# First attention: TensorE's order within a unit written out anew, search 15 tiles ahead, parts loaded one pair further ahead

### Which function is being tuned?

```python
def _L0_attn_ref(x, ln_scale, ln_bias, wq, wk, wv):
    bs, sl, fdim = x.shape                      # 2, 1024, 128
    h, hd = (NUM_HEADS, HIDDEN_DIM // NUM_HEADS)    # 16, 8
    xn = _layernorm(x, ln_scale, ln_bias)
    q = (xn @ wq).reshape(bs, sl, h, hd).transpose(0, 2, 1, 3)
    k = (xn @ wk).reshape(bs, sl, h, hd).transpose(0, 2, 1, 3)
    v = (xn @ wv).reshape(bs, sl, h, hd).transpose(0, 2, 1, 3)
    scores = jnp.einsum('bhid,bhjd->bhij', q, k)
    probs = jax.nn.softmax(scores / jnp.sqrt(jnp.float32(HIDDEN_DIM)), axis=-1)
    out = jnp.einsum('bhij,bhjd->bhid', probs, v)
    out = out.transpose(0, 2, 1, 3).reshape(bs, sl, -1) + xn
    return out
```

### What does the change do?

Three things are changed. `LEAD`, the number of search tiles given before the first score, goes from 12 to 15 (the second argument of the ring's order in every unit follows from it). The loop over key tiles in TensorE's block is replaced by `unit_of`, which writes out the order of the 16 scores, the ten events of the ring and the four groups of a unit; the order of the events within the ring changes with it, for VectorE too. And the loads of the parts of a pair into its stack are issued one pair earlier (three halves of a pair in the first unit, then one in each unit as before). ScalarE's loop is written in another form with the same instructions in the same order.

```diff
@@
-LEAD = TILES + 4
-FOLD_AT = 6
+LEAD = 2 * TILES - 1
...
-def ring_of_step(u, k):
-
-    m = TILES * u + k + LEAD
-    if m < TILES * UNITS0:
-        yield "search", m
-    if k == LEAD - TILES and u + 1 < UNITS0:
-        yield "turn", u + 1
-    if k == FOLD_AT and u >= 1:
-        yield "fold", u - 1
+RING_OF_UNIT = ("search",) * 5 + ("turn", "search", "fold", "search", "search")
+
+
+def ring_of_unit(u):
+
+    m = TILES * u + LEAD
+    for what in RING_OF_UNIT:
+        if what == "search":
+            yield ("search", m) if m < TILES * UNITS0 else None
+            m += 1
+        if what == "turn":
+            yield ("turn", u + 1) if u + 1 < UNITS0 else None
+        if what == "fold":
+            yield ("fold", u - 1) if u >= 1 else None
@@
-                    pair, x = u // 2 + 2, u % 2
-                    if pair < NPAIR:
-                        if pair >= STACKS:
-                            sp.wait_ge(score_ready, (pair - STACKS + 1) * 2 * 2 * TB)
-                        if pair == NPAIR // B and x == 0:
-                            sp.wait_ge(parts_out[1], 16 * 2)
-                        load_head(pair, x)
+                    for n in range(3) if u == 0 else (u + 2,):
+                        pair, x = n // 2 + 2, n % 2
+                        if pair < NPAIR:
+                            if pair >= STACKS and x == 0:
+                                sp.wait_ge(score_ready, (pair - STACKS + 1) * 2 * 2 * TB)
+                            if pair == NPAIR // B and x == 0:
+                                sp.wait_ge(parts_out[1], 16 * 2)
+                            load_head(pair, x)
@@
+                def unit_of(u):
+
+
+                    scores = iter(range(2 * TB * u, 2 * TB * (u + 1)))
+                    ring = ring_of_unit(u)
+
+                    def next_scores(count):
+                        for _ in range(count):
+                            score(next(scores))
+
+                    def next_place():
+                        event = next(ring)
+                        if event is not None:
+                            give_ring(event)
+
+                    next_scores(1)
+                    next_place()
+                    next_scores(2)
+                    next_place()
+                    next_scores(1)
+                    if u >= 1:
+                        use(u - 1, GROUPS - 1)
+                    next_scores(1)
+                    next_place()
+                    next_scores(1)
+                    next_place()
+                    next_scores(2)
+                    use(u, 0)
+                    next_place()
+                    next_scores(3)
+                    next_place()
+                    use(u, 1)
+                    next_place()
+                    next_scores(2)
+                    next_place()
+                    next_scores(1)
+                    next_place()
+                    next_scores(2)
+                    next_place()
+                    use(u, 2)
@@
                 for u in range(UNITS0):
-                    for k in range(TB):
-                        for x in range(2):
-                            score(u, k, x)
-                        for event in ring_of_step(u, k):
-                            give_ring(event)
-                        if k == 1 and u >= 1:
-                            use(u - 1, GROUPS - 1)
-                        if k % 2 == 1 and k >= 3:
-                            use(u, (k - 3) // 2)
+                    unit_of(u)
                 use(UNITS0 - 1, GROUPS - 1)
                 give_ring(("fold", UNITS0 - 1))
```

More of the change, by code:

```diff
@@ L147, in ring_uses @@
     for u in range(UNITS0):
-        for k in range(TB):
-            yield from ring_of_step(u, k)
+        yield from filter(None, ring_of_unit(u))
     yield "fold", UNITS0 - 1
@@ L499, in _ @@
                 mid(7)
[L501 to L505, removed]
-                        for x in range(2):
-                            e = 2 * (u * TB + k) + x
-                            act.wait_ge(score_ready, e + 1)
-                            act.activation(probs[:, k % PROBS, x, :], score_bank[e % SCORES][:, :], ACT.Exp, scale=SCALE0).then_inc(prob_ready, 1)
-                        if k == 1 and u >= 1:
-                            take(u - 1)
+                for step in range(UNITS0 * TB):
+                    u, k = divmod(step, TB)
+                    if step >= PROBS and step % 2 == 0:
+                        done = (step - PROBS) // 2 + 1
+                        act.wait_ge(used, done)
+                    for x in range(2):
+                        e = 2 * step + x
+                        act.wait_ge(score_ready, e + 1)
+                        act.activation(probs[:, step % PROBS, x, :], score_bank[e % SCORES][:, :], ACT.Exp, scale=SCALE0).then_inc(prob_ready, 1)
+                    if k == 1 and u >= 1:
+                        take(u - 1)
                 take(UNITS0 - 1)
@@ L569, in give_ring, with score @@
                         fold_heads(n, place)
-                def score(u, k, x):
+                def score(e):
+                    step, x = divmod(e, 2)
+                    u, k = divmod(step, TB)
                     pair, half = divmod(u, 2)
-                    rows, e = slice(x * ROW, x * ROW + NST + 2), 2 * (u * TB + k) + x
+                    rows = slice(x * ROW, x * ROW + NST + 2)
                     if k == 0 and x == 0:
                         pe.wait_ge(shift_in[u % 2], 32 * (u // 2 + 1))
-                    if u == 0 and k == 0:
+                    if e == 0:
                         pe.wait_ge(v_out, NCH)
```

### What did one profiled run look like?

The page is one execution under the profiler, slowest core; times in us unless marked ns, Lnnn a source line. Parts: engine busy times, 40 slices in busy tenths (PEclk is TensorE's granted clock), DMA queues, the critical chain, the costliest instruction groups (busy, mean ns, idle before and its releaser), DMA issues. The chain is left out here.

```text
span 1114.7 us, 16176 instructions
## 1 busy us (share of the span) xinstructions
PE 969.4 (87%) x5608; PEld 549.5 (49%) x5608; DVE 728.9 (65%) x1443; ACT 629.0 (56%) x1253; POOL 331.9 (30%) x361
## 2 busy tenths in 40 slices
PE   4698888888988985887589999999999999578998
PEld 2222222222222222522467676767677676466997
DVE  6888888888888883424645454545454554565776
ACT  3267777777777775322345546555565554344665
POOL 4600000000000000000665748493756740221222
PEclk9689999999999998689789999999999999797999
DMA  3320000000000001000000000000000000200000
GB/s 66 142 91 15 22 17 15 21 17 15 20 18 16 20 4 24 4 0 14 1 1 10 1 4 4 10 1 6 11 1 1 5 2 1 77 1 1 11 16 15
DMA packets 22745, 20.02 MB, mean 18 GB/s; under 512 B 5064, under 2 KB 17328, under 8 KB 22664
## 3 DMA queue, kind: packets, MB, share of 16 engines
q1 hardware_dynamic: 22664, 18.99, 5.8%
HBM read 14.26 MB, written 4.59 MB: 17 GB/s over the span
## 5 line engine op out<-in xcount | busy, mean ns | idle before, releaser
L400 DVE TENSOR_REDUCE halves<-max_bank 128x2 f32<-128x1024 f32 x256 | 309.9, 1224 | 40.8 <-PE max_bank L542 32.9
L509 ACT ACTIVATE probs<-score_bank 128x512 f32<-128x512 f32 x512 | 267.5, 602 | 108.6 <-PE score_bank L580 108.5
L1390 PE MATMUL a_sum<-a_turned,a_v 128*128 128x512 f32 (+3 forms) x384 | 158.5, 500 | 0.8 <-ACT a_headsT L1319 0.6
L1145 ACT ACTIVATE a_probs<-a_scores,a_lowest 128x896 f32<-128x896 f32 (+7 forms) x128 | 94.9, 741 | 112.4 <-DVE a_lowest L1140 111.9
L580 PE MATMUL score_bank<-q_stack,k_stack 50*128 50x512 bf16 x512 | 133.8, 392 | 27.4 <-ACT probs L509 24.6
L593 PE MATMUL summed<-probs,v_tile 128*32 128x512 f32 x1024 | 138.1, 612 | 0.2 <-ACT probs L509 0.2
L542 PE MATMUL max_bank<-k_stack,q_stack 48*128 48x512 bf16 x512 | 115.2, 393 | 19.4 <-DVE halves L400 19.2
L580 PEld LDWEIGHTS score_bank<-q_stack,k_stack 50*128 50x128 bf16 x512 | 33.7, 93 | 187.0 <-ACT probs L509 141.0
L1140 DVE TENSOR_REDUCE a_lowest<-a_scores 128x1 f32<-128x896 f32 (+7 forms) x128 | 96.2, 755 | 40.6 <-PE a_scores L1134 40.1
L338 POOL COPY v_tile<-values 128x128 f32<-128x128 f32 x16 | 4.7, 296 | 338.8 <-PE summed L593 338.1
L1381 PE MATMUL a_turn<-identity,a_probs 128*128 128x128 f32 x576 | 96.4, 277 | 4.9 <-ACT a_probs L1145 4.9
(11 more groups left out here) (260 smaller groups left out, 1585.9 us busy)
## 6 DMA issues: line engine op xcount, KB each, us to landing
rope<-in_rope SPq DMA_DIRECT2D x1, 2048.0 KB, 8.0
m_w<-in_L_ffn_mlp_w SPq DMA_DIRECT2D x8, 256.0 KB, 4.5
q_parts<-l_q_parts SPq DMA_DIRECT2D x2, 768.0 KB, 4.9
k_parts<-l_k_parts SPq DMA_DIRECT2D x2, 768.0 KB, 6.3
q_stack<-q_parts SPq DMA_DIRECT2D x30, 48.0 KB
k_stack<-k_parts SPq DMA_DIRECT2D x30, 48.0 KB
x<-in_L_attn_x SPq DMA_DIRECT2D x2, 512.0 KB, 4.1
q_stack<-shift SPq DMA_DIRECT2D x64, 2.0 KB
```

What stands on the lines that cost most here:

```text
L400: dve.reduce_max(halves[:, u % 2, half, :].rearrange("p (x t) -> p x t", x=2)[:, :, qt], max_bank[place % RING][:, :, :], AX_X).then_inc(f ...
L509: act.activation(probs[:, k % PROBS, x, :], score_bank[e % SCORES][:, :], ACT.Exp, scale=SCALE0).then_inc(prob_ready, 1)
L1145: act.activation(probs[:, k % 2, c, 0:row_width(n)], scores[n % 2][:, 0:row_width(n)], ACT.Exp, bias=lowest[:, n % 8:n % 8 + 1], accum_out ...
L1390: pe.matmul(sum_bank[:, skipped(k, j):CH], v[:, BLOCKS[k][0], j, :], turned[:, m % SLOTS, skipped(k, j):CH], start=(j == 0), stop=(TURNED_ ...
```

### How long did it take before?

| what | before |
|---|---|
| time, median of 3 runs | 1109.62 us (1108.86 to 1113.43) |
| time of the profiled execution | 1116.44 us |
| its span | 1114.7 us |
| TensorE busy | 969.4 us, 87% |
| VectorE busy | 728.9 us, 65% |
| ScalarE busy | 629.0 us, 56% |
| GpSimd busy | 331.9 us, 30% |
| VectorE's reductions over search tiles (L400) | 256, 1224 ns each, 309.9 us; 40.8 us idle before them |
| exponentials (L509) | 512, 602 ns each, 267.5 us; 108.6 us idle before them |

### What did the forecast say?

The prediction took VectorE to bound the first attention: about 24 us of its idle time saved, 3 us added at the end, so -21 us to 1088.5 us, between 1079 and 1103; chance of faster 0.83.

### What happened to the run time?

The kernel now needs 2.9% less time.

The changed kernel took 1078.64 us (median of 4 runs, 1074.13 to 1081.86), the kernel before beside it 1110.08 us (4 runs). The ratio, taken over all these runs, is 0.9709, with a 95% interval of 0.9667 to 0.9751; the medians differ by 31.4 us.

The account below looks back on a forecast made before the run.

Parts of the forecast that it names:

- VectorE sets the pace there, and the clock isn't at stake: First attention: VectorE busy 35.63 of 40 us, ScalarE 29.57; clock at its upper level (1.00), so no clock gain.
- About 24 of the 27.3 us of VectorE's idle time ahead of search tiles go, and that is the gain: First attention: VectorE idles 88 times for search matmuls, 27.3 us in all; about 24 us expected to go.
- At most 0.1 us is left of each gap: First attention, about three gaps of 0.31 us per unit: search issued 0.23 us sooner leaves at most 0.1 us each.
- The gap comes from a search tile that stands behind group and score pair, and a tile directly behind the group closes it: TensorE, first attention: new order puts a ring place directly behind three of four groups, one score before it behind the fourth.
- Three tiles more of scores at the end cost 3.1 us: After the last reduction: search 15 tiles ahead instead of 12 leaves six more exponentials, an estimated 3.1 us.
- The earlier loads only guard the deeper search: Loads of parts, first attention: issued earlier only to guard the deeper search, adding no busy time.
- Slower, 1125 us, if single scores no longer run beside their partner: First attention: seven unpaired scores add 1.6 us per unit against 0.85 gained, about 1125 us; chance of slower 0.06.

### Why was the prediction right in its direction and too small in its size?

The forecast was 1088.5 us, 21 us less than before; 1078.64 us were measured, 31.4 us less and 0.4 us below the range of 1079 to 1103 us. The main cause of the measured outcome is TensorE's new order within a unit, above all in its second half: with the order alone the kernel took 1073.9 us against 1112.17 us, 38.3 us less, and a unit of the first attention 10.68 us instead of 11.98 us. The deeper search and the earlier loads took some of it back. That the time came so near to the range is in part luck: the gain of the order was put too low and the cost of depth and loads too low as well, and the two errors work against each other.

- **VectorE sets the pace there, and the clock isn't at stake.** Right. VectorE went from 35.63 to 38.73 busy us of 40, at a granted clock of 1.00 both times.
- **About 24 of the 27.3 us of VectorE's idle time ahead of search tiles go, and that is the gain.** This is the step that failed, in its size: the order alone brought 38.3 us. The listed waits were close to the forecast (20.0 us of them went, apart from one wait near the start), but they are not all that is lost. Of the 1.31 us that a unit became shorter from the kernel before to the changed one, the gaps are 0.72 (three of 0.31 us before, one of 0.21 after). Another 0.44 are in the reductions: the eight of a unit took 9.77 us before (2.49 + 4 x 1.23 + 2.36) and 9.33 us after (3.49 + 1.23 + 4.61). One of them takes 1.22 us either way, but where several find their input ready, the next begins before the last has ended: four in 4.61 us begin 1.13 us apart. A search tile that comes 0.1 us too late costs this overlap, and no row of waits shows it; a listed wait of 0.31 us stands for 0.41 us. Most of the remaining 0.15 us lies behind the joining of a unit's maxima, where the next reduction began 0.28 us after the join's start before (251.53 to 251.81) and 0.08 us after it in the changed kernel (257.18 to 257.26).
- **At most 0.1 us is left of each gap.** Wrong in the changed kernel, where 30 gaps of 0.24 us were left. Nor do the prediction's numbers fit each other: 88 gaps of up to 0.1 us would leave up to 8.8 us, and it took 3.3 us.
- **The gap comes from a search tile that stands behind group and score pair, and a tile directly behind the group closes it.** Too narrow. The new order was also misread: the tile stands directly behind two of the four groups and one score behind the other two, not three and one. With the tile first in every step of the old order a unit took 12.36 us, more than before; with the scores put back between group and tile at two places of the new order it took 10.86 instead of 10.67 us. What counts by these runs is how TensorE's long pieces, four groups and a fold of about 1.06 us each, lie between VectorE's reductions. Before, TensorE stood 0.41 us at the tile behind the turn with a group still to do; then group, tile, fold, tile and group followed, with one tile between two long pieces each time. The new order does that group while VectorE is on the tile and the turn ahead, and leaves two tiles behind the fold. With the group put back behind the tile, which also leaves no tile between group and fold, a unit took 11.63 us, and VectorE waited 1.08 us for the fold. With group and fold moved and scores in pairs as before it took 11.41 us; with the new second half whole 10.93 us; with the first half too 10.68 us. With the group moved alone and the fold left in place the kernel took 1162.93 us, in part at a lower granted clock (0.83 to 0.86 from 100 to 400 us).
- **Three tiles more of scores at the end cost 3.1 us.** Right in the new order: from the last reduction to the last copy of sums 16.8 us passed with 12 tiles (378.7 to 395.5) and 19.9 us with 15 (383.9 to 403.8). In the old order it was 17.5 us with 12 and 24.7 us with 15, where the granted clock fell to 0.50 near the end.
- **The earlier loads only guard the deeper search.** Wrong, a term that the sum lacked. The first unit issues eighteen loads of parts instead of six, and the two small loads with the maxima to subtract queue up behind them: TensorE's matmul stood 6.62 us for them, had no listed wait with the loads as before, and stood 4.87 us with the 2048 KB table moved out of the way. Behind the 6.62 us the granted clock was 0.50 for 5 us. The deeper search does fill one wait: with 12 tiles TensorE stood 3.67 us for the first unit's rows to subtract, with 15 under 0.4 us. Depth and loads together moved the last copy of sums 8.3 us later (395.5 to 403.8). In the old order they made the kernel 11.3 us slower (1123.46 us), part of it by the lower clock at the end.
- **Slower, 1125 us, if single scores no longer run beside their partner.** It didn't come: the 512 score matmuls were busy 133.6 us in the changed kernel, 138.8 us with the order alone and 133.8 us before, where 1.6 us for each of 32 units would be 51 us. Nor does the 1125 us follow from its terms: 0.75 us in each of 32 units and 3 us for the tail are 27 us more, about 1137 us.

By the profiles the last copy of sums moved by -39.9 us for the order and +8.3 us for depth and loads, together -31.6 us. Open is what each of the new counts of scores is worth. Depth 15 was never run without the earlier loads, so what it is worth alone is open too; together they never paid in these runs.

### What carries over to other kernels?

Where an engine in the middle of the chain sets the pace, count the gain of feeding it from the distance between the starts of its instructions where they are dense, not from the waits in the profile: here the waits showed 27.3 us and 38.3 us were to be had. In an in-order queue, spread the long instructions so that each falls while the pacing engine still has a tile to work on, and judge an order as a whole: one of its moves alone, with a lower granted clock as well, made this kernel 4.6% slower. A load issued earlier delays the small loads behind it, so look for what else the queue carries at that moment: here two loads of 2 KB came too late by 6.62 us.

### What was not expected of the hardware?

Reductions of 1.22 us each (128 x 1024 f32 out of PSUM) started 1.13 us apart when their input was ready. Two in 2.49 us lay about 1.26 us apart: the second one's search tile ended at 250.23 us (249.63 + 0.60), just as the first reduction did (249.00 + 1.23). The profile lists no wait between them, though 0.13 us is lost.

Small loads of 2 KB waited for the queue ahead of them, 8.2 us from issue (74.61 us) to the matmul that needed them (82.85 us). With the 2048 KB table issued ahead of the parts it was 6.2 us (73.18 to 79.34). The row of the changed kernel's transfer rate from 60 to 85 us, in forty slices:

```profile
GB/s 0 0 0 0 0 3 3 10 39 72 49 82 56 7 69 62 56 75 46 20 49 69 39 95 151 193 282 419 413 426 419 419 419 315 79 72 46 52 43 16
```

It stands at 413 to 426 GB/s from about 77 to 81 us, and the matmul that needs the small loads starts only behind that. The Trainium skill, "DMA: Bandwidth & Descriptors", section "Queues, rings and completion order", says that each DMA engine takes its descriptors in the order of its ring; the trace agrees.

The granted clock depended on the order as well: with one group moved alone it was 0.83 to 0.86 over the stretches of 100 us from 100 to 400 us, where the kernel before had 1.00, and the changed one too from 120 us to the end of its reductions. In one unit it was 1.00 from 244 to 248 us, 0.86 from 248 to 252 us, where TensorE stood 0.89 us at the fold, and 0.72 from 252 to 256 us. What lowered the clock was not isolated.
